# Second expert layer: six table columns through ScalarE's queue, two shared products ahead of the last positions

**Trace summary.** How to read it: one execution, slowest core, us unless ns; L and a number is a source line. 1 busy time by engine, 2 the same in 40 slices (tenths; PEclk the granted TensorE clock), 3 DMA queues, 4 the chain that set the end, 5 groups by cost and what they waited for, 6 DMA issues and landing times.

```text
span 629.7 us, 11008 instructions
## 1 busy us (share of the span) xinstructions
PE 539.3 (86%) x3454; PEld 359.4 (57%) x3454; DVE 352.4 (56%) x1068; ACT 224.1 (36%) x445; POOL 305.1 (48%) x311
## 2 busy tenths in 40 slices
PE   3899999999897898997999999999849577579772
PEld 1567676676565644544677777777514335257552
DVE  6897878888885588021344444444308966124325
ACT  3266767757674131110233333332202241113220
POOL 2230250264353336776877777777612435065630
PEclk9999999999999898998899999999959677859997
DMA  8300200400000350001588888888262011545745
GB/s 294 133 35 2 60 10 18 161 2 2 1 3 1 114 161 2 2 2 44 156 264 272 262 261 260 272 250 256 104 258 98 18 35 30 181 128 184 222 151 201
DMA packets 45090, 77.26 MB, mean 123 GB/s; under 512 B 13138, under 2 KB 21018, under 8 KB 44912
## 3 DMA queue, kind: packets, MB, share of 16 engines
q1 hardware_dynamic: 36016, 63.92, 32.0%
q0 software_dynamic: 9024, 12.72, 6.5%
HBM read 69.79 MB, written 14.66 MB: 134 GB/s over the span
## 4 chain that ended last, share of the span: by engine, by line
PE 61%; DVE 10%; DMA 7%; POOL 6%; issue 6%; SPq 5%; ACT 3%; POOLq 0%; DVEq 0%; ACTq 0%
PE bank L1802 14%; PE bank L1621 9%; PE bank L1820 9%; PE bank L1607 6%; POOL table L542 5%; PE bank L1636 5%; PE bank L1522 3%; PE bank L1810 3%; PE bank L1792 2%; DMA stage<-rows_x,table_sb 2%; PE bank L1530 2%; SPq L401 2%; SPq L392 1%; PE bank L1940 1%; DMA stage<-token_y 1%
## 5 line engine op out<-in xcount | busy, mean ns | idle before, releaser
L1802 PE MATMUL bank<-stage 128*128 128x352 f32 x312 | 111.3, 481 | 7.1 <-DMA stage<-in_w 6.6
L560 POOL DMA_INDIRECT stage<-rows_x,table_sb x78 | 79.2, 1016 | 51.5 <-DMA table_sb<-table 22.6
L566 POOL DMA_INDIRECT token_y<-stage,table_sb x78 | 79.8, 1022 | 35.9 <-issue 18.8
L844 DVE CUSTOM_DVE_ANT_0 stage<-bank,stage 128x512 f32<-128x512 f32 x128 | 80.8, 687 | 15.1 <-PE bank L1607 12.3
L1330 ACT ACTIVATE stage<-bank 128x512 f32<-128x512 f32 x128 | 69.5, 598 | 47.5 <-PE bank L1621 47.5
L1820 PE MATMUL bank<-stage,e_hT 88*128 88x256 f32 x312 | 82.1, 386 | 1.0 <-DVE e_hT L1145 1.0
L1138 DVE TENSOR_TENSOR e_h<-e_act,bank 128x176 f32<-128x176 f32 x78 | 26.4, 338 | 93.1 <-ACT e_act L1420 93.1
L1621 PEld LDWEIGHTS bank<-ident,stage 128*128 128x128 f32 x512 | 55.2, 141 | 35.2 <-issue 32.8
L1820 PEld LDWEIGHTS bank<-stage,e_hT 88*128 88x128 f32 x312 | 60.2, 194 | 22.6 <-DVE e_hT L1145 1.5
L1621 PE MATMUL bank<-ident,stage 128*128 128x128 f32 x512 | 69.9, 279 | 3.1 <-ACT stage L1330 2.7
L1802 PEld LDWEIGHTS bank<-stage 128*128 128x128 f32 x312 | 55.5, 199 | 27.6 <-DMA stage<-in_w 7.7
(11 more groups left out here) (233 smaller groups left out, 747.3 us busy)
## 6 DMA issues: line engine op xcount, KB each, us to landing
stage<-in_w SPq DMA_DIRECT2D x30, 704.0 KB, 7.4
stage<-in_w SPq DMA_DIRECT2D x48, 352.0 KB, 3.4
stage<-token_y SPq DMA_DIRECT2D x4, 1024.0 KB, 7.9
stage<-in_w SPq DMA_DIRECT2D x18, 176.0 KB
stage<-in_ctxT SPq DMA_DIRECT2D x4, 512.0 KB, 4.5
stage<-in_mask SPq DMA_DIRECT2D x4, 512.0 KB, 8.0
rows_x<-xn SPq DMA_DIRECT2D x8, 256.0 KB, 5.5
stage<-token_y SPq DMA_DIRECT2D x4, 512.0 KB, 5.1
```

The source lines that it names most:

```text
L560: gp.indirect_dma_start(out=xg[:, u, :], out_offset=None, in_=xn_dram[y.n][:, :], in_offset=bass.IndirectOffsetOnAxis(column[:, 0:1], 0), ...
L566: gp.indirect_dma_start(out=y_dram[y.n][:, :], out_offset=bass.IndirectOffsetOnAxis(column[:, 1:2], 0), in_=e_y[:, u, :], in_offset=None, ...
L844: V.tensor_tensor_reduce(out=z_sb[:, s % 2, j, :], in0=bank[j][:], in1=mask[:, b % 2, k // 4, :], scale=-1.0, scalar=BIG, op0=ALU.add, op1 ...
L1802: last = M.matmul(bank[2 + u % 2][:, 0:2 * I_EXP], xgT[:, u, c, :], w13[:, u, c, :], start=(c == 0), stop=(c == CC - 1))
```

**Old kernel.**

| what | before |
|---|---|
| time, median (range) of 3 | 628.83 us (628.62 to 632.7) |
| the profiled execution's own time, its span | 631.5 us, 629.7 us |
| busy: PE, DVE, POOL, ACT | 539.3, 352.4, 305.1, 224.1 us |
| chain that ended last, by engine | PE 61%, DVE 10%, DMA 7%, POOL 6%, issue 6%, SPq 5%, ACT 3% |
| PE busy, granted clock, 525.00 to 530.30 us | 5.22 us, 0.53 |
| the same, 533.50 to 544.00 us | 10.45 us, 1.00 |
| the same, 544.00 to 554.00 us | 1.35 us, 0.65 |
| the same, 554.00 to 563.00 us | 7.45 us, 0.50 |
| the same, 563.00 to 580.00 us | 17.00 us, 0.97 |
| DMA share, 533.50 to 544.00 us | 0.73 |

**Reference program.**

```python
logits = einsum('td,ed->te', X, gate_w)            # 1024 tokens, 8 experts
scores = sigmoid(logits)
_, idx = top_k(scores + router_bias, 2)
w = take_along_axis(scores, idx); w = w / sum(w)   # two weights a token
h1, h3 = X @ W1[e], X @ W3[e]                      # 256 -> 176 each
out = sum over the two experts of w * ((silu(h1) * h3) @ W2[e])
shared = (silu(X @ sw1.T) * (X @ sw3.T)) @ sw2.T   # 352 wide
x = x + tanh(g_ffn[1]) * (out + shared)
```

**Patch.** The columns of the first six tiles of the second layer are no longer issued by SyncE behind the weights. ScalarE waits for the plan, loads the twelve numbers into its registers, waits for the scatters and issues the six columns, ahead of the second half's silus of the shared expert. SyncE no longer loads the six chunks, and goes from the weights to the columns of the next six tiles. On TensorE, the products out of shared tiles 0 and 1 stand ahead of `positions(3)`; those of tiles 2 and 3 stay behind it.

```diff
@@ SyncE, experts(y)
-                early = []
                 for p in range(PAIRS):
                     own = None if y.own else owners(p)
-                    if not y.own:
-                        early.append((own, chunks(p)))
                     load_w(w13, wi, p, p, "ld_w13_", own)
                     load_w(w2, wo, p, p, "ld_w2_", own)
...
                 else:
-                    for t in range(2 * PAIRS):
-                        column(t, early[t // 2][0][t % 2], early[t // 2][1][t % 2], "tab_ld" if t < PAIRS else "tab_b")
                     for p in range(PAIRS, 2 * PAIRS):
                         own, part_of = owners(p), chunks(p)
@@ ScalarE
                 soften(g)
+            act.wait_ge(fs[1]["plan_ready"], 1)
+            first = [(act.value_load(owner[0:1, t:t + 1], min_val=0, max_val=L1.E - 1), act.value_load(chunk[0:1, t:t + 1], min_val=0, max_val=NT))
+                     for t in range(2 * PAIRS)]
+            act.wait_ge(fs[1]["scattered"], 16 * NT * L1.K)
+            for t, (e, j) in enumerate(first):
+                act.dma_start(table[1][:, t, :], tab_dram[1].rearrange("(j p c) w -> j p c w", p=P, c=L1.cols)
+                              [bass.ds(j, 1), :, bass.ds(e, 1), :].rearrange("j p c w -> p (j c) w")).then_inc(
+                                  fs[1]["tab_ld" if t < PAIRS else "tab_b"], 16)
             for m in range(len(L1.chunks), 2 * len(L1.chunks)):
                 silu_shared(m)
-            act.wait_ge(fs[1]["plan_ready"], 1)
             experts(L1)
@@ TensorE
             logits_mixed(3)
+            pe.wait_ge(f1["up_free"], len(L1.chunks))
+            down_shared(L1, range(QT))
             positions(3)
-            pe.wait_ge(f1["up_free"], len(L1.chunks))
-            down_shared(L1, range(HT))
+            down_shared(L1, range(QT, HT))
```

**Outcome.** The kernel now needs 0.76% less time.

The kernel after took 625.91 us, the median of 20 runs (620.25 to 630.97); the kernel before, run 20 times beside it, 630.53 us (625.37 to 633.97). The ratio is 0.9924, with a 95% interval of 0.99 to 0.9949: about 4.8 us faster, less than 1%. The profiled execution after has a span of 623.3 us (629.7 before).

The account below looks back on a forecast made before the run. The prediction took the chain through SyncE's queue, columns behind twelve weight loads, then gathers, to bound the tiles' start. Columns 6.6 us earlier, less 1 (shared DMA) and 1 (later plan), gave 4.6, perhaps more: 628.8 - 4.8 = 624.0 us (620.8 to 627.8).

Parts of the forecast that it names:

- The sum: Whole kernel: 6.6 - 1 - 1 = 4.6 us, perhaps a little more where the gap shrinks, so 628.8 - 4.8 = 624.0 us.
- the 4.6 us of the forecast: Start of the second layer's tiles: columns 6.6 us earlier, less 1 for shared DMA engines and 1 for moved products.
- load the twelve numbers of the plan in 6.6 us: ScalarE after the plan: twelve register loads at SyncE's 0.55 us each take 6.6 us, to about 536.8 us.
- issue at SyncE's pace: ScalarE after its register loads: three columns at about 0.61 us each, issued by 538.6 us.
- the 1 us taken off for shared DMA engines: Column landing: about 1 us off the 6.6 us gain, as columns now share DMA engines with weights (share 0.73).
- The cost of the moved products: TensorE before the last positions: twelve matmuls fill a 2.37 us gap, delaying the plan 0.5 to 3 us; 1 taken.
- the shared expert would be done before the first rows of x: Before the tiles: delayed silus let the shared expert end at about 547.5 us, rows of x arriving at about 548.
- ScalarE's first silu was due at 20.6: Second half of the shared expert: first silu waits for ScalarE's issues, moving from 537.1 to about 541.5 us.
- no gain from the clock: First tiles on TensorE: a gap still stands before them, so no clock gain is counted.
- the gain lasts: After the first tiles: later weight loads start when first products in are done, so most gain lasts to the end.
- SyncE's own relief: SyncE's queue: freed of six chunks and six columns, it reaches the next work earlier; no size given.

**Why the prediction was right, and which steps missed.**

The forecast was 624.0 us (620.8 to 627.8), 4.8 us faster; the runs gave 625.91 us, a ratio of 0.9924 (0.99 to 0.9949), which is 4.8 us. The sum came out right, but two of its steps did not; they missed in opposite directions, so that it came so close is in part luck.

- **Main cause: the table columns no longer stand behind twelve weight loads in SyncE's queue.** With the columns on ScalarE's queue and TensorE's order left as it was, the kernel took 626.17 us, ratio 0.9934 (0.9898 to 0.9971), so this part accounts for nearly all of the gain. Counted from the start of the last logits (TensorE's last router products before the plan, which says which expert and part each tile has), the first gather was issued at 28.3 us before and at 23.7 us after, the 4.6 us of the forecast. The forecast had ScalarE load the twelve numbers of the plan in 6.6 us and issue at SyncE's pace: the trace has 6.6 us for the loads (532.83 to 539.45), and the issue of the third column starts 2.1 us after that. Landing took 3.8 us (median of the six) where 3.1 was read before: the 1 us taken off for shared DMA engines was about right.
- **The cost of the moved products.** The forecast took 1 us, between 0.5 at the full clock and 3 at the half. In the profile of the whole change they took 4.52 us, and the plan came 1.3 us later: near the term and within its bounds. In the execution of the kernel after with three unused matmuls added behind them they took 5.32 us, and the plan came at 12.0 us in place of 9.1, 0.8 of it from slower logits. Moved without the columns, they made the kernel slower: 634.54 us, ratio 1.0096.
- **Missed: the shared expert would be done before the first rows of x.** Counted from the start of the last logits, the forecast had it at 26.6 us; it ended at 29.1, while the first rows landed at 26.4. TensorE waits for it ahead of its first work on the tiles, so the transposes of all three tiles came behind it. The third gather landed at the same time, so what this cost is the part of the work that would have fitted between the gathers: the first tile product came 1.4 us after the third landing, where it had been 0.5 before; 0.9 us is an estimate from these. ScalarE's first silu was due at 20.6 and ran at 22.6, which is 2.0 of the 2.5 us: in the trace its issues lasted until 543.58 us, and then came a function table load of 1.28 us, which before had run in idle time, at 522.24 us, and now stood on the path to the silu at 544.97. TensorE's second pair of shared products also ran at the half clock (4.95 us for 2.86). So the first tile product moved by 3.7 us (34.2 to 30.5), not by 4.6. A run of the kernel after with three unused matmuls ahead of that second pair speaks against that half clock as the cause: the pair took 0.4 us less, and counted from the plan the first tile product came after 20.1 us all the same.
- **Missed: no gain from the clock.** The forecast counted none, as a gap stays before the tiles. In the profile this more than made up for the step before. TensorE's gap ahead of the tiles fell from 8.19 to 1.45 us, and the first two tiles ran at a granted clock of 1.00 (2.4 GHz) where they had had 0.50 (1.2 GHz): their products took 1.35 us each in place of 2.56 and 2.55. The third product came 7.6 us earlier, 3.7 of it at the first product already; the other 3.9 us are this. Filling the gap of the kernel before with seven matmuls that nobody uses did the same with no column moved: 1.35 us for each, the third product 4.2 us earlier, the end 3.6 us. In time that run gave 0.9968 (0.9932 to 1.0003), and its mean granted clock was 0.945 over 12 runs against 0.936 over 32 of the kernel before. So the profile and the clocks show the effect, and the times bound it at 4.3 us.
- **Right: the gain lasts.** The later weight loads start when the first products in are done, so they moved along. Of 7.6 us gained at the third product all were left at the end of the span (108.8 to 101.0 us), though much of the chain there runs through SyncE's queue in both kernels. SyncE's own relief, six loads and six issues fewer, was not tested apart; as the stage gained only 0.2 us more behind the third product, little can come from it.

The profiles show 7.8 us for this stage, the timed runs 4.8; why they differ is not shown. A possible reason is that the first two tiles do not meet the half clock in every execution. The kernel before was profiled with both at the half; with one product moved, and with the columns first on SyncE, the first tile ran at the half clock and the second at the full. But each kernel was profiled once, so how often the kernel before meets it was not measured.

Why both moved products without the columns cost 6 us stays open. The profile of that run shows a plan 1.0 us later, the second pair at the half clock and an end 0.2 us later. Moving one product gave a ratio of 1.0006, with the later products at the half clock as well. The mean granted clock does not tell the two apart: against the kernel before beside it, it was 0.931 to 0.936 with both moved, and 0.933 to 0.938 with one. In the execution in which the moved pair ran fully at the half clock (5.32 us) the plan came 2.9 us later than before; that is half of the cost at most. With the columns moved, the same step is not seen as a cost (0.9924 against 0.9934 without it). There the rows show both sides: the plan comes later, but TensorE's next wait shrinks from 3.41 to 1.23 us, and the shared product behind it takes 3.64 us in place of 5.21.

**What to carry to other kernels.**

A small load that starts the next stage should not queue behind large ones that are needed later; but the engine that issues it pays with its own work, so count its register loads, its issues and any table load that these uncover. Sending the small loads first on the same queue got the first gather out four us sooner still and gained no more (0.9961, 0.9927 to 0.9995, against 0.9924), as the gathers then took 6.6 us to land beside the large loads in place of 2.7: look at what the large loads meet when they move. And when a gap ahead of dense TensorE work shrinks, price the work behind it at both clocks: in these profiles 3.9 of the 7.6 us at the third tile came from the clock.

**What the runs showed of the hardware.**

- A register load cost ScalarE the same as SyncE: twelve in 6.6 us, each in pieces of 0.28 and 0.15 us.
- The stretch of the span ahead of this stage, untouched by any edit, differed between the profiled executions: the last logits started between 520.95 and 526.40 us. The granted clock from 180 to 240 us was 0.94 in two of them and 0.89 in the others. The Trainium skill, in TensorE: Matmul & The Clock Gate, section "What's actually happening", calls the number of matmuls at the low clock variable from run to run; the products out of a pair of shared tiles agree: 4.22, 4.52 and 5.32 us for the same twelve matmuls in the same place, in the profiles of the three kernels with both products moved.
- A load of ScalarE's function table takes 1.28 us. The Trainium skill gives about 1283 ns for it in ScalarE: Activation LUTs, section "What ACT_TABLE_LOAD costs"; this trace agrees. The page adds a drain of about 1380 ns to every switch of tables, and there the trace differs: after the load of 543.67 to 544.95 us the silu starts at 544.97.
